# Softmax's shifts brought to the queries by DMA instead of by TensorE and ScalarE

### What is the reference?

```python
# block 0: each token through its two experts
for e in range(E):
    h = relu(xs @ W1[e] + b1[e])
    ye = h @ W2[e] + b2[e]
    ...
# block 1
scores = jnp.einsum('bqhd,bkhd->bhqk', q, k)
attn = jax.nn.softmax(scores.astype(jnp.float32), axis=-1)
out = jnp.einsum('bhqk,bkhd->bqhd', attn, v).reshape(b, s, HIDDEN)
return out @ wo.T
```

### What was edited?

In block 0's expert stage the register with a tile's offset is loaded one tile earlier, before the waits of the tile ahead of it. In the attention the three parts of the shifts are laid out as 24 columns of one 128 x 128 bf16 tile; SyncE transposes it with one DMA, waits for that, and issues six DMAs of four rows of 128 elements into one row of the queries each. TensorE's transposes, ScalarE's copies and their turn among the three score banks are gone. The maxima run 24 matmuls ahead (in place of 16), beyond the chunk.

```diff
+            def weights_of(j):
+                return dve.value_load(r0.weight_at[0:1, j:j + 1], min_val=0, max_val=(EXPERTS - 1) * STRIDE0)
-            def fetch(j):
-                at = dve.value_load(r0.weight_at[0:1, j:j + 1], min_val=0, max_val=(EXPERTS - 1) * STRIDE0)
+            def fetch(j, at):
                 nc.vector.tensor_copy(wt[:, j % R, :], WB[:, bass.ds(at, STRIDE0)]).then_inc(w_ready, 1)
             for j in range(R - 1):
-                fetch(j)
+                fetch(j, weights_of(j))
+            ahead = weights_of(R - 1)
             for j in range(SLOT_TILES0):
                 if j + R - 1 < SLOT_TILES0:
                     if j:
                         dve.wait_ge(y_out, j)
-                    fetch(j + R - 1)
+                    fetch(j + R - 1, ahead)
+                if j + R < SLOT_TILES0:
+                    ahead = weights_of(j + R)
                 dve.wait_ge(y_ready, j + 1)
...
-    AHEAD = 16
+    AHEAD = 24
...
-    SHIFTS_AT, COPY_AT = 28, 4
+    COPY_AT = 4
...
-        shift = sb("shift", [P, TPC, P], BF16)
+        shift = sb("shift", [P, P], BF16)
+        shiftT = sb("shiftT", [P, 2, P], BF16)
...
+        bank_of = lambda n, s: S_BANK + (n * S + s) % R
+        shifts_until = lambda m: 16 * 2 * PARTS * (m // 2 + 1)
         @block.sync
         def _(sp):
+            def place_shifts(m):
+                pair, c = divmod(m, QC)
+                sp.wait_ge(shift_ready, m + 1)
+                if m >= 2:
+                    sp.wait_ge(shift_in[m % 2], shifts_until(m - 2))
+                sp.dma_start_transpose(shiftT[:, m % 2, :], shift[:, :]).then_inc(turned[m % 2], 16)
+                sp.wait_ge(turned[m % 2], 16 * (m // 2 + 1))
+                for h in range(2):
+                    for i in range(PARTS):
+                        to = h * HEAD_ROWS + SHIFT + i
+                        of = (h * PARTS + i) * TPC
+                        sp.dma_start(queries[pair % 2][to:to + 1, c * CHUNK:(c + 1) * CHUNK].rearrange("o (t p) -> o t p", t=TPC),
+                                     shiftT[of:of + TPC, m % 2, :]).then_inc(shift_in[m % 2], 16)
...
+            place_shifts(0)
             for n in range(NCHUNKS):
                 pair, c = divmod(n, QC)
                 if c == 0 and 1 <= pair < NPAIRS - 1:
                     sp.wait_ge(p_used, n * S // G)
                     load_rows(k, sp, U, pair + 1, 0, q_loaded[(pair + 1) % 2])
                     load_rows(k, sp, U, pair + 1, 1, k_loaded[(pair + 1) % 2])
+                if n + 1 < NCHUNKS:
+                    place_shifts(n + 1)
                 place_sums(n)
                 if c == 2 and pair:
                     store_inverses(k, sp, inverses_dram, pair - 1)
...
             def parts(m):
                 pool.wait_ge(neg_ready, m + 1)
                 if m:
-                    pool.wait_ge(shiftT_ready, m)
-                of = lambda i: shift[:, :, :].rearrange("p t (h r) -> p h t r", h=2)[:, :, :, SHIFT + i]
+                    pool.wait_ge(turned[(m - 1) % 2], 16 * ((m - 1) // 2 + 1))
+                of = lambda i: shift[:, 0:2 * PARTS * TPC].rearrange("p (h i t) -> p h i t", h=2, i=PARTS)[:, :, i, :]
...
-            def shifts(m):
-                pe.wait_ge(shift_ready, m + 1)
-                free_bank("shifts", m)
-                out = bank[:, bank_of("shifts", m), :].bitcast(BF16)
-                for t in range(TPC):
-                    mm = nc.tensor.transpose(out[:, t * P:(t + 1) * P], shift[:, t, :], k.identb[:, :])
-                mm.then_inc(shiftT_ready, 1)
             def score(n, s):
                 pair, c = divmod(n, QC)
                 if s == 0:
-                    pe.wait_ge(shift_in, 2 * (n + 1))
-                free_bank("score", n, s)
+                    pe.wait_ge(shift_in[n % 2], shifts_until(n))
+                free_bank(n, s)
...
-            def take_shifts(m):
-                act.wait_ge(shiftT_ready, m + 1)
-                pair, c = divmod(m, QC)
-                for h in range(2):
-                    rows = slice(h * HEAD_ROWS + SHIFT, h * HEAD_ROWS + SHIFT + PARTS)
-                    nc.scalar.activation(queries[pair % 2][rows, c * CHUNK:(c + 1) * CHUNK],
-                                         bank[rows, bank_of("shifts", m), 0:HALF].bitcast(BF16), ACT.Copy).then_inc(shift_in, 1)
```

More of the change, by code:

```diff
@@ L1381, in softmax_attention @@
         left = sb("left", [P, 2, 2 * TPC])
-        shift = sb("shift", [P, TPC, P], BF16)
+        shift = sb("shift", [P, P], BF16)
+        shiftT = sb("shiftT", [P, 2, P], BF16)
         sumsT = sb("sumsT", [P, SR, HALF])
-        (cleared, copy_allowed, v_loaded, m_ready, m_out, neg_ready, shift_step, shift_ready, shiftT_ready, shift_in, s_ready,
+        (cleared, copy_allowed, v_loaded, m_ready, m_out, neg_ready, shift_step, shift_ready, s_ready,
          p_ready, p_used, sums_out) = (
             sem(n) for n in ("cleared", "copy_allowed", "v_loaded", "m_ready", "m_out", "neg_ready", "shift_step", "shift_ready",
-                             "shiftT_ready", "shift_in", "s_ready", "p_ready", "p_used", "sums_out"))
+                             "s_ready", "p_ready", "p_used", "sums_out"))
+        shift_in, turned = ([sem(f"{n}{par}") for par in range(2)] for n in ("shift_in", "turned"))
         attn_in, sums_in, inv_ready = k.attn_in, k.sums_in, k.inv_ready
@@ L1446, in _ @@
         def _(pool):
-            pool.memset(shift[:, :, :], 0.0).then_inc(cleared, 1)
+            pool.memset(shift[:, :], 0.0).then_inc(cleared, 1)
             def before_copy():
@@ L1503, in _, with free_bank @@
             pe.wait_ge(cleared, 1)
[L1505 to L1513, removed]
+            def free_bank(n, s):
+                if n * S + s >= R:
+                    pe.wait_ge(p_ready, n * S + s - R + 1)
             def maximum(m, a):
@@ L1541, in score @@
                 if s == 0:
-                    pe.wait_ge(shift_in, 2 * (n + 1))
-                free_bank("score", n, s)
+                    pe.wait_ge(shift_in[n % 2], shifts_until(n))
+                free_bank(n, s)
                 rows = head_rows(head_of(s))
                 at = keys_of(s) * P
-                nc.tensor.matmul(bank[:, bank_of("score", n, s), :], keys[pair % 2][rows, at:at + P],
+                nc.tensor.matmul(bank[:, bank_of(n, s), :], keys[pair % 2][rows, at:at + P],
                                  queries[pair % 2][rows, c * CHUNK:(c + 1) * CHUNK], start=True, stop=True).then_inc(s_ready, 1)
@@ L1571, in _ @@
                 maximum(1, a)
-                if a == AHEAD // 2:
-                    shifts(0)
                 if a >= AHEAD - FIRST_SCORES:
@@ L1586, in _ @@
                         ahead += 1
-                    if s == SHIFTS_AT - 1 and not last:
-                        shifts(n + 1)
                     g = s // G - 1
@@ L1613, in exponential @@
                     act.wait_ge(p_used, groups)
-                nc.scalar.activation(probs[:, s % PR, :], bank[:, bank_of("score", n, s), :], ACT.Exp).then_inc(p_ready, 1)
+                nc.scalar.activation(probs[:, s % PR, :], bank[:, bank_of(n, s), :], ACT.Exp).then_inc(p_ready, 1)
             def take_sums(n):
@@ L1622, in take_sums @@
                 nc.scalar.activation(sumsT[:, n % SR, :], bank[:, O_BANK, 0:HALF], ACT.Copy).then_inc(sums_out, 1)
-            take_shifts(0)
             for n in range(NCHUNKS):
@@ L1629, in _ @@
                         take_sums(n - 1)
-                    if s == SHIFTS_AT - 1 and n + 1 < NCHUNKS:
-                        take_shifts(n + 1)
             take_sums(n)
```

### Where does the old version spend its time?

One profiled execution on the slowest core, in us unless ns is written; L12 is line 12 of the kernel. 1 busy time (PEld: TensorE's weight loads), 2 busy tenths in 40 slices (PEclk: granted clock), 3 DMA queues, 4 the chain that ended last, 5 costly groups with the idle time before them and its releaser, 6 DMA issues. The chain is left out here.

```text
span 1864.8 us, 40224 instructions
## 1 busy us (share of the span) xinstructions
PE 1639.4 (88%) x15695; PEld 648.0 (35%) x15695; DVE 1526.5 (82%) x1809; ACT 1415.9 (76%) x2789; POOL 312.7 (17%) x607
## 2 busy tenths in 40 slices
PE   6784879665598999999999999999999999999996
PEld 5453753254495222222222222222222222222223
DVE  4752435758845999999999999999999999999972
ACT  3012547424442799999999999999999999999995
POOL 3471007516210000000000000000000000002232
PEclk9897999757797899999999999999999999999997
DMA  8114112221131001101011010010100101101032
GB/s 252 50 52 132 35 53 52 66 63 57 44 55 38 2 4 21 17 8 20 7 19 21 4 21 10 15 21 3 22 14 11 21 4 21 20 5 32 16 61 58
DMA packets 75356, 66.45 MB, mean 36 GB/s; under 512 B 19520, under 2 KB 63552, under 8 KB 74912
## 3 DMA queue, kind: packets, MB, share of 16 engines
q1 hardware_dynamic: 69024, 51.30, 12.1%
q0 software_dynamic: 6144, 12.60, 2.4%
HBM read 25.31 MB, written 23.20 MB: 26 GB/s over the span
## 5 line engine op out<-in xcount | busy, mean ns | idle before, releaser
L1647 DVE TENSOR_REDUCE at_tops<-bank 128x1 f32<-128x1024 f32 x1024 | 1180.3, 1216 | 44.4 <-PE bank L1526 37.0
L1614 ACT ACTIVATE experts_then_probs<-bank 128x512 f32<-128x512 f32 x2048 | 1093.1, 600 | 37.4 <-PE bank L1546 22.3
L1526 PE MATMUL bank<-keys,queries 64*128 64x512 bf16 x2048 | 643.9, 388 | 12.4 <-POOL at_shift L1447 4.3
L1546 PE MATMUL bank<-queries,keys 64*128 64x512 bf16 x2048 | 630.4, 383 | 21.3 <-ACT experts_then_probs L1614 14.8
L1562 PE MATMUL bank<-experts_then_probs,values 128*32 128x256 f32 x8192 | 641.2, 390 | 0.0
L1562 PEld LDWEIGHTS bank<-experts_then_probs,values 128*32 128x32 f32 x8192 | 167.8, 108 | 367.2 <-ACT experts_then_probs L1614 294.1
L1546 PEld LDWEIGHTS bank<-queries,keys 64*128 64x128 bf16 x2048 | 129.0, 93 | 475.4 <-ACT experts_then_probs L1614 412.3
L1466 POOL CAST at_shift<-at_neg 128x8 bf16<-128x8 f32 x64 | 14.0, 218 | 1083.3 <-DVE at_neg L1640 1083.3
L1526 PEld LDWEIGHTS bank<-keys,queries 64*128 64x128 bf16 x2048 | 128.8, 94 | 50.9 <-DVE at_tops L1647 46.2
L646 DVE COPY ep_weights<-WB 128x642 f32 x72 | 35.8, 497 | 82.8 <-DVE ep_slots L657 47.8
L1606 ACT ACTIVATE queries<-bank 3x512 bf16<-3x512 bf16 x128 | 75.4, 589 | 31.7 <-PE bank L1536 28.7
(11 more groups left out here) (246 smaller groups left out, 1397.2 us busy)
## 6 DMA issues: line engine op xcount, KB each, us to landing
queries<-operand_parts SPq DMA_DIRECT2D x192, 32.0 KB
keys<-operand_parts SPq DMA_DIRECT2D x192, 32.0 KB
sorted_pairs<-zeros SPq DMA_DIRECT2D x16, 288.0 KB, 3.3
xnT<-at_sumsT SPq DMA_DIRECT2D x256, 8.0 KB
sums<-at_sumsT SPq DMA_DIRECT2D x256, 1.0 KB
ep_slots<-sorted_pairs SPq DMA_DIRECT2D x4, 768.0 KB, 7.8
made_of_pairs<-ep_slots SPq DMA_DIRECT2D x4, 768.0 KB, 3.7
sorted_tokens<-zeros SPq DMA_DIRECT2D x8, 312.0 KB, 3.4
```

The costliest lines, as they stand in the source:

```text
L1526: mm = nc.tensor.matmul(bank[:, unit_bank(u) + a % WIDE, :], queries[pair % 2][rows, at:at + P], keys[pair % 2][rows, kb * CHUNK:(kb + 1) ...
L1546: nc.tensor.matmul(bank[:, bank_of("score", n, s), :], keys[pair % 2][rows, at:at + P], queries[pair % 2][rows, c * CHUNK:(c + 1) * CHUNK] ...
L1614: nc.scalar.activation(probs[:, s % PR, :], bank[:, bank_of("score", n, s), :], ACT.Exp).then_inc(p_ready, 1)
L1647: nc.vector.tensor_reduce(tops[:, m % 2, h * TPC + qt, kb // WIDE:kb // WIDE + 1], bank[:, at:at + WIDE, :].rearrange("p b n -> p (b n)"), ...
```

### How long did it take before?

| what | value |
|---|---|
| time, median of 3 | 1867.01 us |
| the profiled execution: its time, its span | 1866.96 us, 1864.8 us |
| TensorE (PE) busy | 1639.4 us, 88% |
| VectorE (DVE) busy | 1526.5 us, 82% |
| ScalarE (ACT) busy | 1415.9 us, 76% |
| GpSimd (POOL) busy | 312.7 us, 17% |
| copies of shifts into the queries on ScalarE (L1606), 128 of them | 75.4 us |
| a store of inverses (L1333), issue to landing | 1.5 us |

### What did the forecast say?

It took VectorE to set the pace in the expert block and nearly so in attention, with SyncE's in-order queue adding stalls: 1867 - 16 + 220 + 8 + 4 = 2083 us, range 2030 to 2160.

### What happened to the run time?

Slower: a run takes 10.9% more time than it did.

The changed kernel takes 2070.11 us (median of 4 runs, 2069.96 to 2071.6) against 1866.85 us (median of 4 runs of the kernel before): 1.109 times the time of before, 95% interval 1.107 to 1.111. The span of the profiled execution is 2068.4 us, 203.6 us more than before.

A forecast was written before the change was run, and what follows sets the result against it.

The forecast's parts named there:

- The stall of 15 to 16 us in 14 pairs: Attention, first chunk of a pair: shifts queue behind the next pair's row loads on SyncE, everything stops; about 220 us added.
- The hand-over of about 8 us: Attention, after the loads: transpose about 2.4 us, six issues of about 0.67 each, landing about 1.6, until near 1335 us.
- The other chunks: Attention chunks without the row loads: the 8 us just fit the lead; no change counted, at worst 1 to 2 us each.
- a stall at each chunk's shifts: Attention: VectorE's maxima idle 37.0 us for TensorE, 0.4 us per chunk; removing transposes and copies wins at most about 25 us.
- perhaps 8 more: Attention, last pair: the inverses' loads on SyncE's queue add perhaps 8 us.
- The offset read a tile sooner in the expert stage: First expert block: takes away most of TensorE's 18.8 us idle for the copies of weights; 16 us saved.
- The longer lead of the maxima: Attention: maxima running 24 ahead cost 4 us more.

### Why was the prediction right?

The prediction was 2083 us with a range of 2030 to 2160; 2070.11 us was measured. The main cause is the one that it named: the queue of SyncE issues in order, and in 14 of the 64 chunks (512 queries of a pair of heads each) the shifts, the negated row maxima, stand behind 26 DMAs that load the next pair's rows. In one of them the loads are issued from 1311.31 to 1329.6 us, the shifts have been ready since 1313.77, and TensorE's score waits 15.51 us for their landing. With the same 26 loads cut in two halves around the shifts, and nothing else moved, the time fell from 2070.11 to 1883.34 us, and the 14 chunks from 34.87 to 18.34 us. With the shifts merely put ahead of the loads it was 2005.95 us, and the stall came one chunk later, in chunks of 30.76 us: the queue is short of issue time. That the loads' traffic slows the hand-over does not explain the 14 stalls: in each of them the six small DMAs follow the transpose after 2.23 to 2.27 us, and most chunks without loads have 2.23.

Term by term:

- The stall of 15 to 16 us in 14 pairs, about 220 us together: right, at its lower edge. TensorE's 14 waits are 14.0 to 15.9 us, 15.0 on average and 210.4 together. Against the 19.02 us of a chunk before, the 14 chunks cost 14 x 15.85 = 221.9 us more: a stall costs about 1.5 us besides its wait (below), and an undisturbed chunk is some 0.6 us shorter than before.
- The hand-over of about 8 us (transpose 2.4, six issues of 0.67, landing 1.6): a little too long. In one such chunk it is 2.26 us from the transpose's issue to the first small DMA, 3.73 for the six, 1.08 to the score: 7.07 us.
- The other chunks "just fit the lead; I count no change": this step failed. They became shorter, 18.475 us on average against 19.02, together 25.6 us. The prediction had the gain in hand (a stall at each chunk's shifts, at most 25 us in all) and then set it to zero, because 8 us of hand-over looked like all of the lead. With 7.07 us the shifts arrive in time, and VectorE, busy for 18.20 of 18.20 us in such a chunk, sets the pace. How much of this the longer lead of the maxima gives, and how much the work taken off TensorE and ScalarE, no run separates.
- The 28 loads of the softmax sums' inverses, which the queue issues in one chunk of the last pair, "perhaps 8 more": the cost was mis-sized, and it is 24.1 us. The prediction gave no working for the 8; they are close to the 8.0 to 9.7 us for which the queue issues these 28 loads. The trace shows the transpose issued at 1975.80 us and followed by the six DMAs only at 1994.15; with seven eighths of the loads' data left out the kernel took 2053.8 us and the chunk 27.37 instead of 43.15, so about 16 of the 24.1 us are a wait for the data ahead of the transpose, and the rest is close to those 8. The Trainium skill, "DMA: Bandwidth & Descriptors", section "Queues, rings and completion order", says that each DMA engine consumes the descriptors of a ring in order. The 18.35 us agree with that for the loads of inverses, 64 KB each; behind the loads of rows, 32 KB each, the transpose landed as soon as in most chunks without loads (2.26 us against 2.23), and why these two differ is not shown.
- The offset read a tile sooner in the expert stage, 16 us: right in kind, and 20.8 us in the kernel before with that part alone (1846.17 against 1866.95 us). The 18.8 us that TensorE idled for the copies of weights were the better measure.
- The longer lead of the maxima, 4 us at the start: the stretch from the expert stage's end to the first exponential is 4.1 us longer. The first hand-over by DMA lies in that stretch too, and no run takes the lead alone.

The errors of the last terms go both ways: 25.6 and about 4 us too little gain, 16 us too little loss. That the sum came closer (13 us) than its parts is in that measure luck; the term that decides, the 220 us of stalls, is not.

What keeps the kernel with the halved loads 16 us above the kernel before is shown too: the chunks that come second in a pair take 21.73 us, as the queue is still late there, and the chunk of the inverses' loads takes 43.03. A version with both repaired was not run.

### What carries over to other kernels?

Before work is handed to a DMA queue, lay that queue's own timeline beside the deadline of each hand-over: not its busy share, but what stands ahead of the new DMAs at the moment that they become ready. Issue time is a resource: at about 0.67 us each, 26 DMAs blocked this queue for 17.5 to 18.3 us, and a mere swap of order moved the stall to the next user. A hand-over that is quick in most periods (here the 47 other chunks took 18.475 us on average instead of 19.02) may still lose it all in the few in which a burst shares the queue.

### What did the hardware show that was not expected?

A stall costs more than its length. Windows of the changed kernel before, in and after one stall (length, busy time of each engine, granted clock, DMA share, GB/s):

```profile
1300.00:1320.70 20.70, 20.39 (x222) 5.32 (x224) 20.70 (x20) 19.81 (x38) 1.44 (x7) 1.00 0.12 19
1320.70:1336.70 16.00, 0.56 (x8) 0.07 (x8) 1.59 (x2) 0.86 (x2) 0.00 (x0) 0.63 0.21 32
1336.70:1343.20 6.50, 6.43 (x48) 1.48 (x48) 3.82 (x4) 4.39 (x9) 0.00 (x0) 0.59 0.02 4
1343.20:1359.00 15.80, 15.80 (x173) 4.05 (x168) 15.80 (x16) 14.85 (x29) 0.97 (x5) 1.00 0.03 5
```

TensorE's granted clock is 1.00 (2.4 GHz) until it runs dry, 0.63 on average in the stall, and still 0.59 in the 6.5 us after it, most of it at the lower level of 1.2 GHz; a score matmul then takes 0.60 to 0.63 us instead of 0.38 to 0.39. In these 6.5 us ScalarE gets 4.39 us of work done. The Trainium skill, "TensorE: Matmul & The Clock Gate", section "What's actually happening", calls the throttled state the default, from which activity releases the engine. The windows agree: the clock falls while TensorE has nothing to do and is back at 1.00 after it has worked again. A chunk of 34.87 us is 16.5 us longer than the mean of 18.39 us of the chunks beyond a pair's first two, about 1.5 us more than TensorE's wait, which is 15.0 us on average over the 14 stalls. How much of this the low clock costs, and how much the refilling of the three engines' pipeline of work, no run separates.

The read of an offset into a register cost more than the 46 ns that the trace of before records for it. With the read between addition and copy, VectorE paused 0.75 us there (the copy's line in the trace of before; start us, length us, idle time before it):

```profile
254.54 0.50 DVE L646 COPY ep_weights<-WB 128x642 f32 x1 [0.75 <-DVE ep_slots L657]
```

With the read a tile sooner, the copy starts 0.13 us after the addition, as these lines of the changed kernel show:

```profile
166.03 0.29 DVE L661 TENSOR_TENSOR ep_slots<-bank,ep_weights 128x128 f32<-128x128 f32 x1 [5.25 <-PE bank L625]
166.45 0.50 DVE L647 COPY ep_weights<-WB 128x642 f32 x1
```
